# Skip term on PE, gates and B-C products ahead of the last filter, groups turned one by one, bias row weighted on GpSimd

### Which function is being tuned?

```python
def _hydra(u, in_w, conv_w, conv_b, dt_bias, A_log, D, fcD_w, norm_w, out_w):
    zxbcdt = u @ in_w.T                        # z 256, xBC 288, dt 8
    ...
    xBC = silu(_causal_conv(xBC, conv_w, conv_b))        # 7 taps
    ...                                                   # y_fw, y_bw: scans both ways
    y = shifted(y_fw) + shifted(y_bw)
    y = y + xs * jnp.repeat(xs @ fcD_w.T + D, HD, axis=-1)   # the skip term
    yz = y * silu(z)
    y = yz * rsqrt(mean(yz * yz, -1) + 1e-05) * norm_w
    return y @ out_w.T

h = gelu(x @ w_down.T + b_down)
xmid = h
h = _hydra(h, *hp)
h = _hydra(h, *hp)
h = xmid + alpha * xmid + (1.0 - alpha) * h
x = x_init + h @ w_up.T + b_up
# then layernorm, router and experts
```

### What does the change do?

The skip term's diagonal matrices are no longer added on DVE to the kernel of steps; PE multiplies the inputs by them in a pass of its own, into the same accumulation. On PE the gates' projection and the B-C products stand ahead of the last filter (products between its two groups), the two early taps are gone, and each group is turned just ahead of its segment sums. The bias row for the router is weighted and halved on POOL, so PE needs one matmul for it; this matmul and the mean squares stand elsewhere. The first bias addition on DVE stands ahead of the layers. ACT loads the Silu table ahead of its wait and copies a turned group ahead of that group's exponential.

```diff
@@ gpsimd, after shifts(1)
+            pool.wait_ge(mid_w_loaded, 48)
+            pool.wait_ge(wn_made, 2)
+            products = WSUM...[:, 0:EC * NOUT]...
+            pool.tensor_tensor(products, WN[:, :, DM:], BUPC[:, :].unsqueeze(2).broadcast_to([P, EC, NOUT]), ALU.mult).then_inc(bias_step, 1)
+            n = EC // 2
+            for step in range(1, WSUM_STEPS + 1):
+                pool.wait_ge(bias_step, step)
+                pool.tensor_tensor(products[:, 0:n, :], products[:, 0:n, :], products[:, n:2 * n, :], ALU.add).then_inc(bias_step, 1)
+                n //= 2
@@ vector
             stats(1, 1)
+            with_bias(0)
...
-            def with_skip(y, g):
-                dve.wait_ge(dg_made[g], y + 1)
-                dve.wait_ge(gs_step[g], 2 * y + 1)
-                V.tensor_tensor(GH[:, g, 0, :, :], GH[:, g, 0, :, :], DG[:, g, :, :], ALU.add).then_inc(gs_step[g], 1)
...
-                if y == 0:
-                    with_bias(0)
                 reaching_products(y)
-                for g in range(GROUPS):
-                    scaled_products(y, g)
-                    both_ways(y, g)
-                    skip_factors(y, g)
-                    skip_diagonals(y, g)
-                    with_skip(y, g)
-                for g in range(GROUPS):
-                    kernel_of_steps(y, g)
+                scaled_products(y, 0)
+                both_ways(y, 0)
+                skip_factors(y, 0)
+                skip_diagonals(y, 0)
+                skip_factors(y, 1)
+                scaled_products(y, 1)
+                both_ways(y, 1)
+                kernel_of_steps(y, 0)
+                skip_diagonals(y, 1)
+                kernel_of_steps(y, 1)
@@ scalar
+                A.preload_act_table_set("silu_and_others")
                 act.wait_ge(bc_filled, y + 1)
...
+                act.wait_ge(z_filled, y + 1)
+                A.activation(SZ..., Z_PS[:, :], ACT.Silu).then_inc(z_made, 1)
+                second_part(0)
                 act.wait_ge(conv_step, TAPS * (y + 1))
                 A.activation(XS[:, 0, :], CONV[:, :], ACT.Silu).then_inc(xs_made, 1)
-                act.wait_ge(z_filled, y + 1)
-                A.activation(SZ..., Z_PS[:, :], ACT.Silu).then_inc(z_made, 1)
+                second_part(1)
                 A.preload_act_table_set(LN_EXP)
                 for g in range(GROUPS):
+                    act.wait_ge(gd_made[g], y + 1)
+                    A.copy(XT..., turned(g)).then_inc(xt_made[g], 1)
                     act.wait_ge(seg_filled[g], y + 1)
                     A.activation(W..., SEG_PS[g][:, 0:NH * L], ACT.Exp).then_inc(seg_exp[g], 1)
-                    act.wait_ge(gd_made[g], y + 1)
-                    A.copy(XT..., turned(g)).then_inc(xt_made[g], 1)
@@ tensor
             def linear_bias():
-                for e in range(EC):
-                    last = mm(LIN_PS[LIN_BIAS][:, 0:NOUT], BUPC[:, e:e + 1].broadcast_to([P, P]), WN[:, e, DM:], start=e == 0, stop=e == EC - 1)
+                pe.wait_ge(bias_step, WSUM_STEPS + 1)
+                mm(LIN_PS[LIN_BIAS][:, 0:NOUT], EMEANS[:, :], WSUM...[:, 0:NOUT], start=True, stop=True).then_inc(lin_filled, 1)
...
                 for g in range(GROUPS):
-                    if g == 1 and EARLY_TAPS[y]:
-                        filtered([X1_PS[0][:, 0:GT]], 0, P, y, [0], 0, EARLY_TAPS[y])
...
                 filtered([BC_PS[...]...], P, NBC, y, range(GROUPS)).then_inc(bc_filled, 1)
+                gates(y)
                 for g in range(GROUPS):
-                    filtered([X1_PS[g][:, 0:GT]], 0, P, y, [g], 0 if g else EARLY_TAPS[y]).then_inc(x1_filled[g], 1)
+                    if g == 1:
+                        products(y)
+                    filtered([X1_PS[g][:, 0:GT]], 0, P, y, [g]).then_inc(x1_filled[g], 1)
...
+            def skips(y, g):
+                pe.wait_ge(dg_made[g], y + 1)
+                pe.wait_ge(xt_made[g], y + 1)
+                ...
+                by_head(y, g, DG, True, False)
+
+            def results(y, g):
+                pe.wait_ge(w_made[g], y + 1)
+                by_head(y, g, W, False, True).then_inc(y_filled[g], 1)
...
             for y in range(LAYERS):
                 project(y)
-                gates(y)
-                products(y)
-                by_time(y)
                 for g in range(GROUPS):
+                    by_time(y, g)
                     segments(y, g)
...
                     linear_up()
-                for g in range(GROUPS):
-                    results(y, g)
-                for g in range(GROUPS):
-                    out_project(y, g)
+                skips(y, 0)
+                results(y, 0)
+                skips(y, 1)
+                results(y, 1)
                 if y == 0:
                     linear_bias()
+                out_project(y, 0)
+                mean_squares(y, 0)
+                mean_squares(y, 1)
+                out_project(y, 1)
```

More of the change, by code:

```diff
@@ L47 @@
 LAYERS = 2
-EARLY_TAPS = (0, 2)
 CROW = 32
@@ L199, in program @@
         SEG_PS, Y_PS, O_PS = [DT_PS, BC_PS], [[X0_PS, X1_PS[0]], [X1_PS[1], XT_PS[0]]], [Z_PS, F_PS]
+        MS_PS = [X0_PS, X1_PS[0]]
         LIN_PS = [DT_PS, BC_PS]
@@ L232, in program @@
         base_step = sem("base_step")
-        early_exp, gate_step, owt_made, tapw_made, turn_made = (sem(n) for n in (
-            "early_exp", "gate_step", "owt_made", "tapw_made", "turn_made"))
+        early_exp, gate_step, owt_made, taps_and_shift, turn_made = (sem(n) for n in (
+            "early_exp", "gate_step", "owt_made", "taps_and_shift", "turn_made"))
         u0_made = sem("u0_made")
@@ L250, in program @@
         xm_made, hf_made, x3_filled = sem("xm_made"), sem("hf_made"), sem("x3_filled")
-        lin_filled, lin_copied, shift_made, sdev_made, mean_made = (sem(n) for n in (
-            "lin_filled", "lin_copied", "shift_made", "sdev_made", "mean_made"))
+        lin_filled, lin_copied, bias_step, sdev_made, mean_made = (sem(n) for n in (
+            "lin_filled", "lin_copied", "bias_step", "sdev_made", "mean_made"))
         mid_filled, mid_made, sqx_made, sum_made, sum_kept, ls_made = (sem(n) for n in ("mid_filled", "mid_made", "sqx_made", "sum_made", "sum_kept", "ls_made"))
@@ L328, in _ @@
             sp.dma_start(OWT[:, :, :], d["owt"]).then_inc(scan_w_loaded, 16)
-            sp.dma_start(BUP[:, :], d["b_up"].partition_broadcast(P)).then_inc(last_w_loaded, 16)
+            sp.dma_start(BUP[:, :], d["b_up"].partition_broadcast(P)).then_inc(mid_w_loaded, 16)
             sp.dma_start(WUP[:, :], d["wup"]).then_inc(last_w_loaded, 16)
@@ L374, in shifts @@
                 pool.tensor_scalar(SHIFT[:, 0:1], RSTD[:, 1, t:t + 1], 1.0, None, ALU.add)
-                pool.tensor_scalar(SHIFT[:, 1:2], MV[:, t, 0:1], RSTD[:, 1, t:t + 1], -1.0, ALU.mult, ALU.mult).then_inc(shift_made, 1)
+                pool.tensor_scalar(SHIFT[:, 1:2], MV[:, t, 0:1], RSTD[:, 1, t:t + 1], -1.0, ALU.mult, ALU.mult).then_inc(taps_and_shift, 1)
             def weight_sums():
@@ L410, in _ @@
             pool.tensor_tensor(TAPW[:, :, :], TAPB[:, :, :], INW[:, DIN + P:2 * DIN + NBC].unsqueeze(1).broadcast_to([P, TAPS, P + NBC]),
-                               ALU.mult).then_inc(tapw_made, 1)
+                               ALU.mult).then_inc(taps_and_shift, 1)
             rstd(1, 1)
             shifts(1)
+            pool.wait_ge(mid_w_loaded, 48)
+            pool.wait_ge(wn_made, 2)
+            products = WSUM[:, :, :].rearrange("p e n -> p (e n)")[:, 0:EC * NOUT].rearrange("p (e n) -> p e n", n=NOUT)
+            pool.tensor_tensor(products, WN[:, :, DM:], BUPC[:, :].unsqueeze(2).broadcast_to([P, EC, NOUT]), ALU.mult).then_inc(bias_step, 1)
[4 more added lines that the diff above has]
+                n //= 2
             for t in range(TILES):
@@ L527, in with_bias @@
                 if t == 0:
-                    dve.wait_ge(last_w_loaded, 16 * 3)
+                    dve.wait_ge(mid_w_loaded, 48)
                 dve.wait_ge(base_step, t + 1)
@@ L647, in both_ways @@
                 V.tensor_tensor(GH[:, g, 0, :, :], GH[:, g, 0, :, :], GH[:, g, 1, :, :], ALU.add).then_inc(gs_step[g], 1)
-            def with_skip(y, g):
-                dve.wait_ge(dg_made[g], y + 1)
-                dve.wait_ge(gs_step[g], 2 * y + 1)
-                V.tensor_tensor(GH[:, g, 0, :, :], GH[:, g, 0, :, :], DG[:, g, :, :], ALU.add).then_inc(gs_step[g], 1)
             def kernel_of_steps(y, g):
-                dve.wait_ge(gs_step[g], 2 * y + 2)
+                dve.wait_ge(gs_step[g], y + 1)
                 dve.wait_ge(seg_exp[g], y + 1)
@@ L827, in copy_linear @@
                 act.wait_ge(lin_filled, part + 1)
-                A.copy(LIN[:, part, :], LIN_PS[part][:, 0:NOUT]).then_inc(lin_copied, 1)
+                A.activation(LIN[:, part, :], LIN_PS[part][:, 0:NOUT], ACT.Copy, scale=float(E) if part == LIN_BIAS else 1.0).then_inc(lin_copied, 1)
             def copy_down(t, src, n):
@@ L894, in _, with second_part @@
```

(73 more changed lines are left out.)

### What did one profiled run look like?

How to read it: one execution, slowest core, us unless ns; L and a number is a source line. 1 busy time by engine, 2 the same in 40 slices (tenths; PEclk the granted TensorE clock), 3 DMA queues, 4 the chain that set the end, 5 groups by cost and what they waited for, 6 DMA issues and landing times.

```text
span 286.4 us, 5302 instructions; the slowest of 8 cores (280.8 to 286.4 us)
## 1 busy us (share of the span) xinstructions
PE 251.9 (88%) x2117; PEld 169.2 (59%) x2117; DVE 106.5 (37%) x320; ACT 80.5 (28%) x215; POOL 29.2 (10%) x99
## 2 busy tenths in 40 slices
PE   0389999999898898898899979998899899898994
PEld 0368556555555555555566546665556699896751
DVE  0613112421243141133225331431323449778542
ACT  1104121221121211122121212222122067765352
POOL 7200000000000000000000013000000720000020
PEclk9999999999999999999999979999999799999798
DMA  7999999999999999999999999999999800000003
GB/s 137 322 340 334 303 354 333 347 343 338 343 327 339 346 342 343 333 343 322 352 338 346 340 323 312 340 355 332 335 336 282 214 21 2 0 3 0 0 2 146
DMA packets 12856, 75.66 MB, mean 264 GB/s; under 512 B 1696, under 2 KB 2080, under 8 KB 4896
## 3 DMA queue, kind: packets, MB, share of 16 engines
q1 hardware_dynamic: 12832, 75.32, 79.2%
HBM read 74.27 MB, written 1.05 MB: 263 GB/s over the span
## 4 chain that ended last, share of the span: by engine, by line
DMA 49%; PE 40%; DVE 5%; ACT 2%; POOL 2%; issue 2%; SPq 1%; DVEq 0%; ACTq 0%
DMA K<-ctx 46%; PE CT_PS L988 15%; DMA X<-x 3%; PE S_PS L1010 2%; PE S_PS L1195 2%; PE CT_PS L1092 2%; PE CTX_PS L1041 1%; PE GEN_PS L1195 1%; PE S_PS L1056 1%; DVE K L643 1%; PE C_PS L1015 1%; PE S_PS L1099 1%; PE S_PS L981 1%; POOL WSUM L381 1%; PE CT_PS L1063 1%
## 5 line engine op out<-in xcount | busy, mean ns | idle before, releaser
L988 PE MATMUL CT_PS<-K,WKV 128*64 128x256 f32 x1024 | 125.5, 387 | 14.0 <-DMA K<-ctx 13.0
L988 PEld LDWEIGHTS CT_PS<-K,WKV 128*64 128x64 f32 x1024 | 72.2, 138 | 49.2 <-ACT CT L807 11.0
L470 DVE TENSOR_REDUCE NEGMAX<-S_PS 128x1 f32<-128x257 f32 x32 | 13.5, 420 | 94.0 <-PE S_PS L1010 94.0
L814 ACT ACTIVATE PR<-S_PS,NEGMAX 128x257 f32<-128x257 f32 x32 | 15.3, 477 | 96.7 <-DVE NEGMAX L470 96.7
L807 ACT COPY CT<-CT_PS 128x256 f32<-128x256 f32 x32 | 11.9, 373 | 53.6 <-PE CT_PS L988 53.6
L397 POOL COPY PL<-PR 128x1 f32<-128x1 f32 x32 | 5.9, 184 | 181.6 <-DVE PR L480 181.6
L1010 PE MATMUL S_PS<-CT,QB 128*128 128x257 f32 x64 | 21.7, 421 | 0.1
L1010 PEld LDWEIGHTS S_PS<-CT,QB 128*128 128x128 f32 x64 | 9.6, 190 | 9.6 <-issue 9.2
L487 DVE TENSOR_TENSOR PD<-PT_PS,CONSTS 32x512 f32<-32x512 f32 x8 | 5.4, 679 | 26.0 <-PE PT_PS L1030 26.0
L1041 PE MATMUL CTX_PS<-PT,C 128*64 128x64 f32 x256 | 14.5, 234 | 0.0
L1023 PEld LDWEIGHTS PT_PS<-CONSTS,PR 128*128 128x128 f32 x64 | 6.5, 143 | 13.0 <-issue 9.2
(11 more groups left out here) (250 smaller groups left out, 287.5 us busy)
## 6 DMA issues: line engine op xcount, KB each, us to landing
K<-ctx SPq DMA_DIRECT2D x62, 1024.0 KB, 26.3
K<-ctx SPq DMA_DIRECT2D x4, 512.0 KB, 26.3
X<-x SPq DMA_DIRECT2D x2, 512.0 KB, 6.9
out<-XN SPq DMA_DIRECT2D x4, 256.0 KB, 2.3
WA<-wa SPq DMA_DIRECT2D x1, 784.0 KB, 26.8
TAPB<-taps SPq DMA_DIRECT2D x1, 616.0 KB, 17.8
WQ<-wq SPq DMA_DIRECT2D x1, 512.0 KB, 8.3
WQK<-wqk SPq DMA_DIRECT2D x1, 512.0 KB, 9.7
```

The costliest lines, as they stand in the source:

```text
L470: V.reduce_max(NEGMAX[:, i % 2:i % 2 + 1], S_PS[i % 2][:, 0:NKV], AX.X, negate=True).then_inc(max_made, 1)
L814: A.activation(PR[:, i % 2, :], S_PS[i % 2][:, 0:NKV], ACT.Exp, bias=NEGMAX[:, one], scale=1.0, accum_out=SUMS[:, one]).then_inc(exp_made, 1)
L988: last = mm(CT_PS[i % 2][c * LKV:(c + 1) * LKV, 0:KMAIN], WKV[:, e, :], K[:, i % SLOTS, e, c, :], start=e == 0, stop=e == EC - 1)
```

### What were the times without the change?

| | |
|---|---|
| time, median of 3 | 287.75 us (287.48 to 288.64) |
| profiled execution's own time | 288.25 us |
| its span, slowest core | 286.4 us (cores 280.8 to 286.4) |
| busy: PE, DVE, ACT, POOL | 251.9, 106.5, 80.5, 29.2 us |
| stretch 236.0 to 252.8 (layer 0) | PE busy 16.04, DVE 13.65, ACT 12.15 us |
| stretch 252.8 to 271.8 (layer 1) | PE busy 17.36, DVE 14.13, ACT 9.87 us |
| granted PE clock, 229.0 to 265.2 | 0.96, then 1.00 |
| granted PE clock, 265.2 to 271.8 | 0.72, then 0.79 |

### What was predicted before the run?

Context streaming bounds the span to about 236 us, then PE and DVE alternate in the layers. Masking 2.0 us earlier plus 1.3 less 0.2 makes 3.1 us; less 0.2 in the tail, 287.75 - 2.9 = 284.85 us, range 283.5 to 286.5.

### Did it help?

Run time went down by 1.3%.

The changed kernel takes 283.43 us (median; 282.75 to 287.45). Set against the kernel before on the same chip the ratio is 0.9872, 95% interval 0.9837 to 0.9907: 1.28% or 3.7 us of 287.6 us less.

The account below looks back on a forecast made before the run.

Parts of the forecast that it names:

- Up to 236 us the change touches nothing: Start of the span to about 236 us: streaming the context takes this time, and the change touches none of it.
- Layer 0 gains 0.4 us: Layer 0: filter overlap and two fewer skip additions gain only 0.4 us, as `linear_up` still precedes the results on PE.
- Layer 1's softplus 1.1 us earlier, layer 0's share included: Between the layers: one matmul replaces sixteen, so DVE's softplus could begin near 252.8 us instead of 253.9.
- Products ahead of the last filter save DVE's 0.9 us wait: Layer 1: DVE's 0.9 us wait for the B-C products goes, masking starts near 258.2 us, 2.0 us earlier.
- After the masking 1.3 us leave DVE, 0.2 us given back: Layer 1 after masking: two skip additions leave DVE, one diagonal moves later: 1.3 us, less 0.2 us waiting for turned groups.
- The tail's clock stays about the same, 0.2 us lost: Tail, PE and ACT in turn: granted clock stays about 0.72, and 0.2 us is given back for later mean squares.
- The rival, a clock that falls already in layer 1's filters and costs 4.5 us: Layer 1's filters: PE's clock falls there, adding some 4.5 us, about 289.4 us; slower in all had chance 0.04.

### Why was the prediction right on the whole and wrong in some of its steps?

The forecast was 284.9 us, 2.9 us less than before, by 0.83 to be faster by over 0.5%. The kernel took 283.43 us, 3.7 us less by the ratio. The direction and the range hold by the ratio (287.75 x 0.9872 = 284.1 us), and the raw median lies just under the range's low end of 283.5 us.

**What made it faster.** Three things. DVE no longer adds the skip term, PE no longer has sixteen matmuls for the bias row between the layers, and a gap of PE in layer 1, where it had waited 1.26 us for DVE ahead of the results, is closed, so that its clock doesn't fall behind it. Done alone in the kernel before, moving the skip term shortened the layers by 1.15 us, and moving the bias row by 1.17 us. The mean squares ahead of the last projection go with another 0.38 us (gating to router's input 5.19 -> 4.81 us). They were not tried alone, and with the skip term put back on DVE in the changed kernel this stretch took 5.05 us, so their share isn't separated. The new order on PE is not a cause behind these: with the old one put back the layers were 0.20 us shorter, and the ratio to the kernel before was 0.9884 against 0.9872. All stages together are 2.62 us shorter, and 0.15 us is given back ahead of layer 0. The rest, about 1.2 us (0.2 to 2.2 us by the ratio's interval), is put down to the clock. That filling the gap ends these falls is shown; their exact price in the metric is not.

**Up to 236 us the change touches nothing.** Not so. The bias addition that now stands ahead of the layers holds up a small GpSimd step, and layer 0's softplus starts 0.15 us later behind its variance (4.17 -> 4.32 us).

**Layer 0 gains 0.4 us.** Right in kind, too large: 12.34 -> 12.09 us, 0.25 us. `linear_up` ends last there, at 246.99 us, and the results follow at once.

**Layer 1's softplus 1.1 us earlier, layer 0's share included.** Right, a little too small: 0.25 us and, between gating and softplus, 5.50 -> 4.45 us, together 1.30 us. With the sixteen bias matmuls back in the changed kernel this stage took 5.05 us, so they are 0.6 us of it. DVE's 1.22 us bias addition stands ahead of softplus in both kernels, and that is why 1.37 us taken from PE gave DVE only that much.

**Products ahead of the last filter save DVE's 0.9 us wait.** The wait went, the gain did not. Softplus to masking fell by 1.01 us as forecast. But the second half of the filter, 1.75 us, now stands between the products and the turning of the first group, and DVE waits 0.23 + 0.69 us for the turned groups. With the old order put back in the changed kernel the layers were 0.20 us shorter, not longer. PE had become the engine that sets the pace, without a gap from its projection to its first result (11.29 us, and 11.18 us in the old order), and there the order only moved a wait from one side of the masking to the other.

**After the masking 1.3 us leave DVE, 0.2 us given back.** This is the step that failed. Masking to gating went from 5.57 to 5.64 us. The saving is real: the skip term alone gave 0.92 us in this stage (5.57 -> 4.65), and putting it back in the changed kernel cost 0.98 us in all. What was mis-sized is the wait for the turned groups: 0.92 us, where 0.2 us was allowed. It was booked as a detail of this stage, when it was the previous stage's 0.9 us come back. Counting PE's work from the projection to the first result would have shown it, since all of it must pass before the gating in either order. A second part had no term of its own in the sum: from the first kernel product to the gating DVE took 1.36 us instead of 1.00 us. PE is still at other work when that product is ready, begins the skip matmuls 0.18 us later, and multiplies by the diagonals before the results. With the skip term moved alone PE had done this while DVE still worked, and it stayed 1.00 us.

**The tail's clock stays about the same, 0.2 us lost.** Wrong in both. The clock was 1.00 on all eight cores there, and the tail got 0.38 us shorter even where it had been 1.00 before. In the kernel before, PE was busy 3.74 of the 5 us ahead of layer 1's gating, and the clock then fell on four of eight cores, which cost each 1.3 to 1.6 us; both of the slowest cores were among them. With five idle matmuls put into PE's gap there and nothing else changed, no core's clock fell, and the slowest core's span averaged 283.8 us instead of 285.1 us (leaving out one execution in which two cores had a mean clock of 0.89). The changed kernel keeps PE busy all 5 us. By the Trainium skill, page "TensorE: Matmul & The Clock Gate", section "What's actually happening", the throttled state is the default and activity releases it; the trace agrees, in that behind layer 1's gating the clock left the 2.4 GHz level only where PE had had a gap. Here not even the skip matmuls are needed for it: with the skip term back on DVE in the changed kernel PE was busy 4.10 of the 5 us, and no core fell there.

**The rival, a clock that falls already in layer 1's filters and costs 4.5 us,** did not come about: in the changed kernel's profile the clock was 1.00 on all eight cores through both layers. A fall ahead of a layer is no idle worry, though. With the bias row back on PE two of eight cores ran layer 0 at a lower clock and took 13.65 and 14.37 us for it instead of 12.09 us. On these two PE had waited 1.75 and 1.51 us just before layer 0, and on none of the other six. There GpSimd's weighting of the taps came late, the bias addition that the change puts ahead of the layers ran behind it (2.70 and 2.50 us instead of 1.18 us), and GpSimd's variance step behind that; the last section has the lines. With the bias row alone moved, where the addition stays behind layer 0, the taps also came late on two cores (1.4 us behind the variance, on the two above 1.8 and 2.0 us); there PE waited only 0.13 and 0.14 us, and no clock fell in layer 0. The changed kernel has the addition in the early place, so this can meet it too. Its profile doesn't show it, and why one core of its unprofiled execution of 287.45 us took 285.6 us, with the others at 280.5 us or less, stays open.

The sum came near because the misses have opposite signs: behind the masking it was 1.2 us less than forecast, and in the tail 0.6 us more (0.38 us won where 0.2 us was to be lost) and about 1.2 us more by the clock, which the forecast had left as it was. That they cancel is luck.

### What carries over to other kernels?

When work is put earlier on an engine, add up all that this engine must do before the next hand-over; a wait removed ahead of one consumer is a gain only if the engine that feeds the next one isn't the one just filled. Where the metric is the slowest of several cores, look at the granted clock of every core and not of one: a gap that costs nothing on the path can set the metric through the clock, and a real gain on the path, like the bias row's 1.17 us, may not show in it: that is 0.4% of the span, and the ratio's interval was 0.4% to either side. Stages measured between the same instructions on each core repeat to 0.02 us here and tell apart what medians cannot.

### What did the runs show of the hardware?

**One gap, two outcomes.** The same instructions ahead of layer 1's gating, with PE busy 3.74 of 5 us and idle for 1.26 us at a stretch, were followed by a fall of the clock on 7 of 16 cores (the kernel before, and the bias row alone) and by none on the other 9. In the profiles of the other six kernels, all with a shorter gap, none of 48 cores fell behind the gating.

**A small GpSimd operation waits out a large DVE addition.** The bias addition of 1024 columns, now ahead of the layers, meets GpSimd's step for the variance. In the changed kernel, start us, us, engine:

```profile
231.28 0.21 DVE L446 BATCH_NORM_AGGREGATE MV<-STATS 128x2 f32<-128x12 f32 x1
231.40 1.18 DVE L541 TENSOR_TENSOR X<-X,K 128x1024 f32<-128x1024 f32 x1
231.56 1.06 POOL L358 TENSOR_TENSOR VE<-MV,EPSC 128x1 f32<-128x1 f32 x1 [1.66 <-DVE MV L446]
...
232.71 0.55 POOL L353 TENSOR_TENSOR RSTD<-VE,MHALF 128x1 f32<-128x1 f32 x1
...
233.35 0.37 ACT L840 ACTIVATE HR<-CT_PS,RSTD 128x128 f32<-128x128 f32 x1 [0.43 <-POOL RSTD L353]
```

and in the kernel before:

```profile
232.15 0.19 POOL L357 TENSOR_TENSOR VE<-MV,EPSC 128x1 f32<-128x1 f32 x1 [2.24 <-DVE MV L435]
```

One column took 1.06 us instead of 0.19 us and ended with DVE's addition, at 232.6 us; ACT then waited 0.43 us for the result. With the bias row alone moved, where DVE's addition stays in its old place, it took 0.19 us again. From the variance to softplus all eight cores took 4.32 to 4.39 us instead of 4.17 us, so this move gave back 0.15 us ahead of layer 0. By the Trainium skill, page "SBUF — State Buffer", section "Who interferes with whom", a DVE instruction with two SBUF inputs contends with a GpSimd instruction that reads SBUF, and the second to issue is blocked until the first ends; the trace agrees, 231.56 + 1.06 us against 231.40 + 1.18 us.

With the bias row back on PE, and the addition in the same early place, one core shows the same in both directions:

```profile
228.27 2.81 POOL L411 TENSOR_TENSOR TAPW<-TAPB,INW 128x1232 f32<-128x1232 f32 x1 [4.20 <-DMA OWT<-owt]
...
229.46 2.70 DVE L531 TENSOR_TENSOR X<-X,K 128x1024 f32<-128x1024 f32 x1 [0.21 <-DMA K<-b_up]
...
231.03 1.18 POOL L358 TENSOR_TENSOR VE<-MV,EPSC 128x1 f32<-128x1 f32 x1
...
232.93 0.37 ACT L830 ACTIVATE HR<-CT_PS,RSTD 128x128 f32<-128x128 f32 x1 [2.24 <-POOL RSTD L353]
...
233.35 0.33 PE L1080 MATMUL S_PS<-CONSTS,HR 128*128 128x128 f32 x1 [1.75 <-ACT HR L830]
```

DVE's addition began beside a large GpSimd operation and took 2.70 us instead of 1.18 us; it ended 1.08 us behind that operation's end. PE stood for 1.75 us, and from 235.2 us on this core's clock was at its lower level. On another core of that run the small GpSimd step began 0.29 us ahead of DVE's addition and took 0.20 us.
